# A two-step-longer expert ring, with turned rows kept in the up-projection's PSUM banks and GpSimd's result scatters made to wait for later TensorE steps

## The chip, the cores and the metric

The kernel runs on one NeuronCore of a Trainium2 chip. The metric is the device time of one execution in microseconds (us), as the median of several runs. A profiled execution lasts a little longer than its span: the span goes from the first recorded instruction to the last.

## The reference, cut to what matters

Input `x` is 16 x 256 tokens of 128 values (4096 tokens in all). After a layer norm the kernel adds three things to `x`: a small attention (a softmax over 16 rows, weights shared by heads), a dense feed-forward part, and a mixture of experts. Only the last one is touched here:

```python
logits = xf @ gate_w + gate_b                    # 4096 x 16
top_vals, top_idx = top_k(softmax(logits), 2)    # two experts for each token
h = einsum('td,edh->teh', xf, w1) + b1           # 16 experts, 128 -> 176
g = einsum('td,edh->teh', xf, w3) + b3
y = einsum('teh,ehd,te->td', silu(h) * g, w2, cw) + cw @ b2
```

The kernel computes only the chosen pairs: 8192 rows (4096 tokens, two places each), sorted by expert into slots of 128 rows. At worst that takes 79 slots, and the kernel always runs 79.

## The kernel before, in words

**First part (to about 103 us).** Layer norm, gate, ranks, dense part and attention scores. GpSimd scatters the normalized rows into `xslot`, a DRAM table sorted by expert, with 64 indirect DMAs (line 468). SP starts to load slots from that table into a ring of 20 buffers `RX` in SBUF (line 358); from slot 17 on it first waits until the second half of the rows has been scattered (line 346, called at line 368).

**The expert ring.** The 79 slots go in 40 pairs, p = 0 to 39. All engines run the same loop over p, each with its own order, and only semaphores tie them. For one pair the chain is:

1. TensorE turns the two slots' rows (two transposes, line 1209) into a PSUM bank; the function is `turn_rows`.
2. ScalarE copies the turned rows to `rxh`, rounded (line 985, `upper`), and VectorE computes the rest `rxl` (line 798, `low`).
3. TensorE does the up projections of the pair: two slots by three matmuls of 352 columns (line 1224), into banks `UP_BANK[p % 2]` and the next.
4. ScalarE takes the silu (line 991, `sg`), VectorE multiplies (line 805, `ra`).
5. TensorE turns `ra` back with four transposes, the second transposes (line 1240), into `AT_BANK`; ScalarE copies them to `raT` (line 999).
6. TensorE does the down projections (line 1255, recorded as eight matmuls) into `DN_BANK`; VectorE scales them by the gate weight into `yb` (line 811) and raises `r_y`.
7. GpSimd scatters the pair's two results to `ydram`, in two indirect DMAs (line 478).

Before a scatter of slot j, GpSimd waits for the landing of scatter j - 6 and counts it in `s_land` (lines 415 and 416). SP waits for the landing of scatter j - 20 before it loads slot j into the same buffer (line 357). SP also fetches finished token rows back from `ydram` (line 372): four fetches of 512 KB among the loads of slots 67 to 73 (`FETCH`), and five more when `s_land` reaches certain counts. VectorE adds the fetched rows to `X` (line 827, at the places in `ADD_AT`, four adds a fetch, then lines 852 and 854), and SP and ScalarE store the output (lines 389, 403, 1007, 1011). The store of line 389 comes behind the last fetch in SP's order.

The order of TensorE in step p is: up projections of p, `turn_rows(p + 2)`, second transposes of p - 1, down projections of p - 2. The pair's result is so made two steps behind its up projections. In the first three steps the last dense matmuls stand ahead (`down(6)`, then `down(7)` and `back(6)`, then `back(7)`).

Of the kernel before, what the change touches and what calls it, by code (L numbers as in the profile page):

```python
# [4 lines left out]
ALU = mybir.AluOpType  # L5
# [115 lines left out]
def build(nc, d):  # L121
    ctx = ExitStack()
    with ctx:
# [86 lines left out]
        ra = sS[:, 0].rearrange("p c w -> p (c w)")[:, 0:4 * F].rearrange("p (b w) -> p b w", b=4)  # L210
# [48 lines left out]

        def steps(run, between={}):  # L260

            for p in range(-1, NP + 2):
                if p in between:
                    between[p]()
                run(p)

        def has(p):
            return 0 <= p < NP

        def width(p):  # L270

            return min(2, NS - 2 * p)

        def ups(p, lo, hi):

            return PS[:, UP_BANK[p % 2]:UP_BANK[p % 2] + width(p), lo:hi]

        def x_bank(p):

            return PS[:, X_BANK[p if p < 4 else 4 + p % 2], 0:width(p) * P]  # L280

        def z_bank(g):
            return 5 if g < 2 else 4 if g < NG - 1 else 6
# [200 lines left out]
        def _(dve):  # L484
# [309 lines left out]

            def low(p):
                q, w = 2 * (p % 2), width(p)
                dve.wait_ge(r_xh, p + 1)
                dve.tensor_tensor(rxl[:, q:q + w, :].rearrange("p b e -> p (b e)"), x_bank(p),  # L798
                                  rxh[:, q:q + w, :].rearrange("p b e -> p (b e)").bitcast(F32), ALU.subtract).then_inc(r_xl, 1)

            def run(p):
                if has(p):
                    q, w = 2 * (p % 2), width(p)
                    dve.wait_ge(r_sg, p + 1)
                    dve.tensor_tensor(ra[:, q:q + w, :], sg[:, q:q + w, :], ups(p, F, F2), ALU.mult).then_inc(r_a, 1)  # L805
                if has(p + 2):
                    low(p + 2)
                if has(p - 2):
                    w, v = width(p - 2), 2 * (p - 2) % UN
                    dve.wait_ge(r_dn, p - 1)  # L810
                    dve.tensor_tensor(yb[:, v:v + w, :], PS[:, DN_BANK, 0:w * P].rearrange("p (b e) -> p b e", e=P),  # L811
                                      RX[:, v:v + w, CWT:CWT + 1].to_broadcast([P, w, P]), ALU.mult).then_inc(r_y, 1)

            def dense_six():
# [14 lines left out]
            low(0)  # L829
            for p in range(-1, NP + 2):  # L830
# [27 lines left out]
        def _(act):  # L858
# [122 lines left out]

            def upper(p):
                q, w = 2 * (p % 2), width(p)
                act.wait_ge(r_tp, p + 1)
                act.activation(rxh[:, q:q + w, :].rearrange("p b e -> p (b e)"), x_bank(p), ACT.Copy).then_inc(r_xh, 1)  # L985

            def run(p):
                if has(p):
                    q, w = 2 * (p % 2), width(p)
                    act.wait_ge(r_up, p + 1)  # L990
                    act.activation(sg[:, q:q + w, :], ups(p, 0, F), ACT.Silu).then_inc(r_sg, 1)  # L991
                if has(p + 2):
                    upper(p + 2)
                if has(p - 1):
                    b, w = (p - 1) % 2, width(p - 1)
                    act.wait_ge(r_at, p)
                    if p == 1:
                        act.wait_ge(k_r1, 1)
                    act.activation(raT[0:FH, b, 0:2 * w * P], PS[0:FH, AT_BANK, 0:2 * w * P], ACT.Copy).then_inc(r_att, 1)  # L999

            upper(0)
# [14 lines left out]
        def _(pe):  # L1016
# [183 lines left out]
                return value[j]  # L1200

            def turn_rows(p):
                if 2 <= p <= 4:
                    pe.wait_ge(r_xl, p)
                v = 2 * p
                pe.wait_ge(d_rx[v % UN // 2], 32 * (v // UN) + 16 * width(p))
                for i in range(width(p)):
                    j = v + i
                    ins = pe.transpose(x_bank(p)[:, i * P:(i + 1) * P], RX[:, j % UN, 1:P + 1], ident)  # L1209
                ins.then_inc(r_tp, 1)  # L1210

            def run(p):
                if has(p):
                    q = 2 * (p % 2)
                    if p == 0:
                        pe.wait_ge(s_wl, NW)
                        pe.wait_ge(s_sm, NG * NB)
                        pe.wait_ge(d_bup, 32)
                        pe.wait_ge(l_w2, 16)
                    pe.wait_ge(r_xl, p + 1)  # L1220
                    for i in range(width(p)):
                        e = expert(2 * p + i)
                        for k, (x, w) in enumerate(((rxh, w13h), (rxl, w13h), (rxh, w13l))):
                            ins = pe.matmul(PS[:, UP_BANK[p % 2] + i, 0:F2], x[:, q + i, :], w[:, bass.ds(e, F2)],  # L1224
                                            start=(k == 0), stop=(k == 2))
                    ins.then_inc(r_up, 1)
                    if has(p + 1) and p % 2:
                        read_experts(p + 1)
                if has(p + 2):
                    turn_rows(p + 2)  # L1230
                if has(p - 1):
                    q = 2 * ((p - 1) % 2)
                    pe.wait_ge(r_a, p)
                    if p == 1:
                        pe.wait_ge(s_pr, NG)
                    else:
                        pe.wait_ge(r_att, p - 1)
                    for i in range(width(p - 1)):
                        for k in range(2):
                            ins = pe.transpose(PS[0:FH, AT_BANK, (2 * i + k) * P:(2 * i + k + 1) * P],  # L1240
                                               ra[:, q + i, k * FH:(k + 1) * FH], ident)
                    ins.then_inc(r_at, 1)
                if has(p - 2):
                    b = p % 2
                    if not has(p - 1):
                        pe.wait_ge(r_att, p - 1)
                    if p == 2:
                        pe.wait_ge(s_za, NG)
                    if p > 2:
                        pe.wait_ge(r_y, p - 2)  # L1250
                    for i in range(width(p - 2)):
                        e = value.pop(2 * (p - 2) + i)
                        for k in range(2):
                            n = FH + 1 - k
                            ins = pe.matmul(PS[:, DN_BANK, i * P:(i + 1) * P], raT[0:n, b, (2 * i + k) * P:(2 * i + k + 1) * P],  # L1255
                                            w2b[0:n, k * P:NE * F2][:, bass.ds(e, P)], start=(k == 0), stop=(k == 1))
                    ins.then_inc(r_dn, 1)

            read_experts(0)

# [89 lines left out]
```

## Time and profile before

| what | us |
|---|---|
| median of 3 runs | 225.08 |
| lowest, highest | 222.85, 227.53 |
| profiled execution, its time | 224.74 |
| its span | 222.2 |
| busy in the span: TensorE, GpSimd, VectorE, ScalarE | 203.0, 157.6, 156.7, 102.3 |

The 2.5 us between span and time lie outside of the recorded instructions. A high busy time doesn't by itself tell which engine sets the end: TensorE's matmuls are pipelined and the recorded spans overlap, so that an engine's gaps, and what ended them, are to be read beside it.

### The profile page before, as it was taken

How to read it: one execution, taken by the hardware profiler on the slowest of the kernel's cores; microseconds unless marked ns; L12 is line 12 of the kernel's file. 1: busy time of each engine (PE TensorE's matmuls, PEld its weight loads, DVE VectorE, ACT ScalarE, POOL GpSimd, SP SyncE). 2: the span in 40 equal slices, each digit the busy share in tenths (PEclk: the TensorE clock that was granted, in tenths of full speed). 3: DMA queues.
4: the chain of work that ended last, by engine and by line, in shares of the span. 5: the costliest groups of instructions: out<-in, count | busy, mean ns of one | idle time of the engine just before them, and what ended most of it. 6: DMA issues, size and time to landing. Idle time of an engine off the chain costs nothing.

```text
span 222.2 us, 4103 instructions
## 1 busy us (share of the span) xinstructions
PE 203.0 (91%) x1177; PEld 155.7 (70%) x1177; DVE 156.7 (71%) x422; ACT 102.3 (46%) x228; POOL 157.6 (71%) x169
## 2 busy tenths in 40 slices
PE   7999989998787979999999999999999999699850
PEld 6655564554355534435799999999999999699710
DVE  5999899749995975565678788886544555378770
ACT  2357897522503473455355444554445544244310
POOL 8217767776767777567677777777777777777772
PEclk9999996999999999999999999999999999699996
DMA  5999299911377997311113434334333467834778
GB/s 167 362 343 426 48 198 211 251 53 49 79 177 209 257 284 203 110 40 53 53 53 98 133 94 126 115 102 115 110 110 105 120 179 196 305 91 155 266 254 260
DMA packets 26377, 36.42 MB, mean 164 GB/s; under 512 B 5138, under 2 KB 21394, under 8 KB 26098
## 3 DMA queue, kind: packets, MB, share of 16 engines
q1 hardware_dynamic: 20708, 22.85, 35.3%
q0 software_dynamic: 5104, 12.79, 20.0%
q10 hardware_dynamic: 544, 0.52, 0.7%
q8 instruction: 10, 0.16, 0.3%
q14 instruction: 11, 0.09, 0.2%
HBM read 21.79 MB, written 14.35 MB: 163 GB/s over the span
## 4 chain that ended last, share of the span: by engine, by line
PE 43%; DMA 18%; issue 12%; POOL 11%; DVE 11%; ACT 3%; POOLq 0%; DVEq 0%
DMA ydram<-fw 17%; POOL ydram L478 11%; PE PS L1089 9%; PE PS L1068 6%; PE PS L1069 5%; PE PS L1224 5%; PE PS L1255 4%; PE PS L1056 3%; DVE XR L505 2%; PE PS L1037 2%; PE PS L1240 2%; PE PS L1095 2%; PE PS L1077 2%; PE PS L1078 2%; DVE st L491 1%
## 5 line engine op out<-in xcount | busy, mean ns | idle before, releaser
L478 POOL DMA_INDIRECT ydram<-fw x79 | 77.9, 986 | 24.1 <-issue 16.8
L468 POOL DMA_INDIRECT xslot<-XR,idx x64 | 64.5, 1008 | 25.6 <-issue 17.7
L1255 PE MATMUL PS<-w2b,sS 89*128 (+1 forms) x316 | 42.9, 278 | 1.0 <-DVE fw L811 1.0
L991 ACT ACTIVATE prod<-PS 128x352 f32<-128x352 f32 (+1 forms) x40 | 18.4, 460 | 49.1 <-PE PS L1224 49.1
L1255 PEld LDWEIGHTS PS<-w2b,sS 89*128 89x128 f32 (+1 forms) x316 | 39.3, 194 | 1.4 <-issue 1.4
L805 DVE TENSOR_TENSOR sS<-prod,PS 128x352 f32<-128x352 f32 (+1 forms) x40 | 20.7, 516 | 22.1 <-ACT prod L991 21.0
L1224 PE MATMUL PS<-w13h,rxh 128*128 x79 | 29.4, 373 | 0.0
L1224 PE MATMUL PS<-w13h,rxl 128*128 x79 | 25.6, 324 | 0.0
L1224 PE MATMUL PS<-w13l,rxh 128*128 x79 | 25.6, 324 | 0.0
L1240 PE MATMUL PS<-kc,sS 128*88 128x128 f32 x158 | 24.2, 276 | 0.0
L999 ACT ACTIVATE sS<-PS 88x512 f32<-88x512 f32 (+1 forms) x40 | 23.5, 588 | 1.4 <-issue 0.6
L811 DVE TENSOR_TENSOR fw<-PS,fw 128x256 f32<-128x256 f32 (+1 forms) x40 | 16.8, 421 | 10.1 <-PE PS L1255 9.7
L1089 PE MATMUL PS<-sS,sw 128*128 128x512 f32 (+1 forms) x48 | 23.7, 632 | 0.0
L898 ACT ACTIVATE sS<-PS,kc 128x512 f32<-128x512 f32 (+1 forms) x18 | 12.2, 685 | 21.7 <-PE PS L1069 21.6
L1068 PE MATMUL PS<-xnT,sw 128*128 128x512 f32 (+1 forms) x36 | 18.8, 604 | 1.4 <-DVE sS L657 1.4
L1069 PE MATMUL PS<-xnT,sw 128*128 128x512 f32 (+1 forms) x36 | 18.4, 592 | 0.0
L1240 PEld LDWEIGHTS PS<-kc,sS 128*88 128x88 f32 x158 | 18.0, 124 | 0.2
L798 DVE TENSOR_TENSOR rxl<-PS,rxh 128x256 fp32r<-128x256 f32 (+1 forms) x40 | 16.5, 415 | 1.7 <-ACT rxh L985 1.7
L1089 PEld LDWEIGHTS PS<-sS,sw 128*128 128x128 f32 (+1 forms) x48 | 9.4, 204 | 10.9 <-issue 10.4
L1209 PE MATMUL PS<-kc,fw 128*128 128x128 f32 x79 | 15.2, 275 | 2.0 <-DMA fw<-xslot 1.8
L657 DVE SCALAR_TENSOR_TENSOR sS<-PS,kc,sS 128x512 f32<-128x512 f32 (+1 forms) x18 | 13.2, 745 | 4.8 <-ACT sS L898 4.8
L985 ACT ACTIVATE rxh<-PS 128x256 fp32r<-128x256 f32 (+1 forms) x40 | 14.9, 375 | 1.8 <-PE PS L1209 1.8
(149 smaller groups left out, 320.3 us busy)
## 6 DMA issues: line engine op xcount, KB each, us to landing
fw<-xslot SPq DMA_DIRECT2D x79, 72.0 KB, 2.0
fw<-wdram SPq DMA_DIRECT2D x1, 2816.0 KB, 10.1
fw<-in_w POOLq DMA_DIRECT2D x1, 2816.0 KB, 17.8
X<-in_x SPq DMA_DIRECT2D x8, 256.0 KB, 6.0
XR<-ydram SPq DMA_DIRECT2D x4, 512.0 KB, 4.3
w2b<-in_w SPq DMA_DIRECT2D x1, 1536.0 KB, 14.0
xnT<-ydram SPq DMA_DIRECT2D x3, 512.0 KB, 4.1
out<-X SPq DMA_DIRECT2D x5, 256.0 KB, 3.9
```

The costliest lines, as they stand in the source:

```text
L468: pool.indirect_dma_start(xslot, bass.IndirectOffsetOnAxis(ap=idx[:, k, t:t + 1], axis=0), XR[:, t, :], None).then_inc(d_sc[k][h][q], 16)
L478: pool.indirect_dma_start(ydram, bass.IndirectOffsetOnAxis(ap=RX[:, v, TOK:TOK + 1].bitcast(I32), axis=0), yb[:, v, :], None).then_inc(d_y ...
L805: dve.tensor_tensor(ra[:, q:q + w, :], sg[:, q:q + w, :], ups(p, F, F2), ALU.mult).then_inc(r_a, 1)
L811: dve.tensor_tensor(yb[:, v:v + w, :], PS[:, DN_BANK, 0:w * P].rearrange("p (b e) -> p b e", e=P), RX[:, v:v + w, CWT:CWT + 1].to_broadcas ...
L991: act.activation(sg[:, q:q + w, :], ups(p, 0, F), ACT.Silu).then_inc(r_sg, 1)
L999: act.activation(raT[0:FH, b, 0:2 * w * P], PS[0:FH, AT_BANK, 0:2 * w * P], ACT.Copy).then_inc(r_att, 1)
L1068: pe.matmul(PS[0:m, k, :], sw1[:, f:f + m], xv, start=True, stop=True)
L1069: pe.matmul(PS[0:m, 2 + k, :], sw3[:, f:f + m], xv, start=True, stop=True).then_inc(s_up, 1)
L1089: ins = pe.matmul(PS[:, z_bank(g), :], sw2[0:k, c, :], sS[0:k, b, c, :], start=(c == 0), stop=(c == NB - 1))
L1224: ins = pe.matmul(PS[:, UP_BANK[p % 2] + i, 0:F2], x[:, q + i, :], w[:, bass.ds(e, F2)], start=(k == 0), stop=(k == 2))
L1240: ins = pe.transpose(PS[0:FH, AT_BANK, (2 * i + k) * P:(2 * i + k + 1) * P], ra[:, q + i, k * FH:(k + 1) * FH], ident)
L1255: ins = pe.matmul(PS[:, DN_BANK, i * P:(i + 1) * P], raT[0:n, b, (2 * i + k) * P:(2 * i + k + 1) * P], w2b[0:n, k * P:NE * F2][:, bass.ds( ...
```

## The change

The ring becomes two steps longer. In step p TensorE now does: up projections of p, `turn_rows(p + 2)`, down projections of p - 4, second transposes of p - 2. The turned rows of pair p + 2 go into columns 352 to 479 of the two up banks that pair p has just been written to (pairs 0 and 1 go to banks 5 and 7). The banks that come free make the second transposes and the down projections double buffered. `r_up` of step p is raised after the turned rows of p + 2, and ScalarE copies these before it takes the silu of p; `low` follows `ra` on VectorE with no wait of its own. `ra` gets six places for four. All loops run four steps beyond the last pair for two, and the adds of fetched rows stand two steps later in the loop. GpSimd waits before the first scatter of pair p for the second transposes of pair p + 2, and before the second one for the up projections of pair p + 5.

```diff
-X_BANK, AT_BANK, DN_BANK = (2, 5, 5, 5, 5, 6), 7, 4
+X_COL, AT_BANK, DN_BANK = F2, (5, 7), (6, 4)
-ADD_AT = tuple(range(64, 84))
+ADD_AT = tuple(range(68, 88))
-            for p in range(-1, NP + 2):
+            for p in range(NP + 4):
 def x_bank(p):
-            return PS[:, X_BANK[p if p < 4 else 4 + p % 2], 0:width(p) * P]
+            if p < 2:
+                return PS[:, AT_BANK[p], 0:2 * P].rearrange("p (b e) -> p b e", e=P)
+            return PS[:, UP_BANK[p % 2]:UP_BANK[p % 2] + width(p), X_COL:X_COL + P]
 # GpSimd
+                    if j == 2 * p:
+                        pool.wait_ge(r_at, min(p + 3, NP))
+                    else:
+                        pool.wait_ge(r_up, min(p + 6, NP))
                     pool.indirect_dma_start(ydram, ...)
 # VectorE, in step p (ra, then low(p + 2), then)
-                if has(p - 2):
-                    dve.wait_ge(r_dn, p - 1)
+                if has(p - 4):
+                    dve.wait_ge(r_dn, p - 3)
 # ScalarE, in step p
                     act.wait_ge(r_up, p + 1)
+                    if has(p + 2):
+                        upper(p + 2)
                     act.activation(sg[:, q:q + w, :], ups(p, 0, F), ACT.Silu).then_inc(r_sg, 1)
-                if has(p + 2):
-                    upper(p + 2)
-                if has(p - 1):
-                    act.wait_ge(r_at, p)
+                if has(p - 2):
+                    act.wait_ge(r_at, p - 1)
 # TensorE, in step p, behind the up projections
-                    ins.then_inc(r_up, 1)
-                if has(p + 2):
-                    turn_rows(p + 2)
-                if has(p - 1):
-                    ... second transposes of p - 1
-                if has(p - 2):
-                    ... down projections of p - 2
+                    if has(p + 2):
+                        ins = turn_rows(p + 2)
+                    ins.then_inc(r_up, 1)
+                if has(p - 4):
+                    pe.wait_ge(r_att, p - 3)
+                    if p > 5:
+                        pe.wait_ge(r_y, p - 5)
+                    ... down projections of p - 4
+                if has(p - 2):
+                    pe.wait_ge(r_a, p - 1)
+                    ... second transposes of p - 2
 # TensorE, ahead of the loop
-            turn_rows(0)
+            turn_rows(0).then_inc(r_tp, 1)
+            pe.wait_ge(s_pr, NG)
+            turn_rows(1).then_inc(r_tp, 1)
```

## Rows read from the trace of the kernel before

**Rows 1.** The page's costliest groups, columns as on the page: GpSimd's result scatters.

```profile
L478 POOL DMA_INDIRECT ydram<-fw x79 | 77.9, 986 | 24.1 <-issue 16.8
```

**Rows 2.** Timeline of GpSimd: start us, us, engine, line, what, idle before it.

```profile
116.78 0.97 POOL L478 DMA_INDIRECT ydram<-fw  x1 [0.30 <-issue]
...
124.65 0.97 POOL L478 DMA_INDIRECT ydram<-fw  x1 [0.30 <-issue]
...
201.63 0.97 POOL L478 DMA_INDIRECT ydram<-fw  x1 [0.30 <-issue]
...
217.47 0.97 POOL L478 DMA_INDIRECT ydram<-fw  x1 [0.30 <-issue]
```

**Rows 3.** Timeline of one step of the ring: TensorE, ScalarE and VectorE.

```profile
152.67 0.41 PE L1224 MATMUL PS<-w13h,rxh 128*128 x1
...
152.95 0.42 DVE L811 TENSOR_TENSOR fw<-PS,fw 128x256 f32<-128x256 f32 x1 [0.20 <-PE PS L1255]
...
153.71 0.38 PE L1209 MATMUL PS<-kc,fw 128*128 128x128 f32 x2
153.91 0.46 ACT L991 ACTIVATE prod<-PS 128x352 f32<-128x352 f32 x1 [1.26 <-PE PS L1224]
...
154.27 0.38 ACT L985 ACTIVATE rxh<-PS 128x256 fp32r<-128x256 f32 x1
...
154.41 0.52 DVE L805 TENSOR_TENSOR sS<-prod,PS 128x352 f32<-128x352 f32 x1 [1.04 <-ACT prod L991]
154.57 0.59 ACT L999 ACTIVATE sS<-PS 88x512 f32<-88x512 f32 x1
154.85 0.42 DVE L798 TENSOR_TENSOR rxl<-PS,rxh 128x256 fp32r<-128x256 f32 x1
155.18 0.41 PE L1224 MATMUL PS<-w13h,rxh 128*128 x1
```

**Rows 4.** Timelines: VectorE's result of pair 3; TensorE's turned rows of pair 8.

```profile
120.20 0.42 DVE L811 TENSOR_TENSOR fw<-PS,fw 128x256 f32<-128x256 f32 x1 [0.20 <-PE PS L1255]
```

```profile
120.96 0.42 PE L1209 MATMUL PS<-kc,fw 128*128 128x128 f32 x2
```

**Rows 5.** Timeline of a VectorE copy that GpSimd waits for, and of GpSimd's next scatter.

```profile
94.22 0.17 DVE L640 COPY XR<-alt 128x8 f32<-128x8 f32 x1
```

```profile
95.25 0.97 POOL L468 DMA_INDIRECT xslot<-XR,idx  x1 [2.46 <-DVE XR L640]
```

**Rows 6.** Timeline of SP: the load of slot 17.

```profile
119.11 0.33 SPq L358 DMA_DIRECT2D fw<-xslot  x1
```

**Rows 7.** Line 358 from 150 to 175 us: time from a load's issue to its landing.

```profile
DMA to landing us min/median/max: 1.9/1.9/1.9
```

**Rows 8.** Timelines: second load of pairs 24 and 34; TensorE's transposes of these pairs.

```profile
157.57 0.33 SPq L358 DMA_DIRECT2D fw<-xslot  x1
...
184.14 0.33 SPq L358 DMA_DIRECT2D fw<-xslot  x1
```

```profile
161.25 0.38 PE L1209 MATMUL PS<-kc,fw 128*128 128x128 f32 x2
...
186.37 0.38 PE L1209 MATMUL PS<-kc,fw 128*128 128x128 f32 x2
```

**Rows 9.** Timeline of TensorE: turned rows of pair 35, up projections of pairs 35 and 38.

```profile
190.82 0.53 PE L1209 MATMUL PS<-kc,fw 128*128 128x128 f32 x2 [1.78 <-DMA fw<-xslot]
...
196.48 0.41 PE L1224 MATMUL PS<-w13h,rxh 128*128 x1
...
203.89 0.41 PE L1224 MATMUL PS<-w13h,rxh 128*128 x1
```

**Rows 10.** Stretches: busy us of PE, PEld, DVE, ACT, POOL; granted clock, DMA share, GB/s.

```profile
191.00:194.50 3.50, 3.50 (x17) 3.44 (x17) 0.98 (x3) 0.97 (x2) 2.89 (x3) 0.51 0.80 279
```

**Rows 11.** Timeline of SP: the last fetch of finished rows.

```profile
211.61 0.32 SPq L372 DMA_DIRECT2D xnT<-ydram  x1
```

**Rows 12.** Timeline of TensorE at the end of the ring: the last pair's down projections.

```profile
210.66 0.68 PE L1255 MATMUL PS<-w2b,sS 89*128 x4 [0.70 <-DVE fw L811]
```

More of the change, by code:

```diff
@@ L796, in low @@
                 q, w = 2 * (p % 2), width(p)
-                dve.wait_ge(r_xh, p + 1)
-                dve.tensor_tensor(rxl[:, q:q + w, :].rearrange("p b e -> p (b e)"), x_bank(p),
-                                  rxh[:, q:q + w, :].rearrange("p b e -> p (b e)").bitcast(F32), ALU.subtract).then_inc(r_xl, 1)
+                dve.tensor_tensor(rxl[:, q:q + w, :], x_bank(p), rxh[:, q:q + w, :].bitcast(F32), ALU.subtract).then_inc(r_xl, 1)
             def run(p):
                 if has(p):
-                    q, w = 2 * (p % 2), width(p)
+                    q, k, w = 2 * (p % 2), 2 * (p % 3), width(p)
                     dve.wait_ge(r_sg, p + 1)
-                    dve.tensor_tensor(ra[:, q:q + w, :], sg[:, q:q + w, :], ups(p, F, F2), ALU.mult).then_inc(r_a, 1)
+                    dve.tensor_tensor(ra[:, k:k + w, :], sg[:, q:q + w, :], ups(p, F, F2), ALU.mult).then_inc(r_a, 1)
                 if has(p + 2):
                     low(p + 2)
-                if has(p - 2):
-                    w, v = width(p - 2), 2 * (p - 2) % UN
-                    dve.wait_ge(r_dn, p - 1)
-                    dve.tensor_tensor(yb[:, v:v + w, :], PS[:, DN_BANK, 0:w * P].rearrange("p (b e) -> p b e", e=P),
+                if has(p - 4):
+                    w, v = width(p - 4), 2 * (p - 4) % UN
+                    dve.wait_ge(r_dn, p - 3)
+                    dve.tensor_tensor(yb[:, v:v + w, :], PS[:, DN_BANK[p % 2], 0:w * P].rearrange("p (b e) -> p b e", e=P),
                                       RX[:, v:v + w, CWT:CWT + 1].to_broadcast([P, w, P]), ALU.mult).then_inc(r_y, 1)
@@ L827, in add_rows @@
                 dve.tensor_tensor(o, rows, o, ALU.add).then_inc(s_l2 if k else s_l1, 1)
-            low(0)
-            for p in range(-1, NP + 2):
+            for p in range(2):
+                dve.wait_ge(r_xh, p + 1)
+                low(p)
+            for p in range(NP + 4):
                 if p == 0:
@@ L983, in upper @@
                 q, w = 2 * (p % 2), width(p)
-                act.wait_ge(r_tp, p + 1)
-                act.activation(rxh[:, q:q + w, :].rearrange("p b e -> p (b e)"), x_bank(p), ACT.Copy).then_inc(r_xh, 1)
+                return act.activation(rxh[:, q:q + w, :], x_bank(p), ACT.Copy)
             def run(p):
@@ L990, in run @@
                     act.wait_ge(r_up, p + 1)
+                    if has(p + 2):
+                        upper(p + 2)
                     act.activation(sg[:, q:q + w, :], ups(p, 0, F), ACT.Silu).then_inc(r_sg, 1)
-                if has(p + 2):
-                    upper(p + 2)
-                if has(p - 1):
-                    b, w = (p - 1) % 2, width(p - 1)
-                    act.wait_ge(r_at, p)
-                    if p == 1:
+                if has(p - 2):
+                    b, w = p % 2, width(p - 2)
+                    act.wait_ge(r_at, p - 1)
+                    if p == 2:
                         act.wait_ge(k_r1, 1)
-                    act.activation(raT[0:FH, b, 0:2 * w * P], PS[0:FH, AT_BANK, 0:2 * w * P], ACT.Copy).then_inc(r_att, 1)
-            upper(0)
+                    act.activation(raT[0:FH, b, 0:2 * w * P], PS[0:FH, AT_BANK[b], 0:2 * w * P], ACT.Copy).then_inc(r_att, 1)
+            for p in range(2):
+                act.wait_ge(r_tp, p + 1)
+                upper(p).then_inc(r_xh, 1)
             steps(run, {0: lambda: z_copy(6), 1: lambda: z_copy(7)})
@@ L1207, in turn_rows @@
                 for i in range(width(p)):
-                    j = v + i
-                    ins = pe.transpose(x_bank(p)[:, i * P:(i + 1) * P], RX[:, j % UN, 1:P + 1], ident)
-                ins.then_inc(r_tp, 1)
+                    ins = pe.transpose(x_bank(p)[:, i, :], RX[:, (v + i) % UN, 1:P + 1], ident)
+                return ins
             def run(p):
@@ L1225, in run @@
                                             start=(k == 0), stop=(k == 2))
-                    ins.then_inc(r_up, 1)
                     if has(p + 1) and p % 2:
                         read_experts(p + 1)
-                if has(p + 2):
-                    turn_rows(p + 2)
-                if has(p - 1):
[L1232 to L1238, printed above, removed]
-                        for k in range(2):
-                            ins = pe.transpose(PS[0:FH, AT_BANK, (2 * i + k) * P:(2 * i + k + 1) * P],
+                    if has(p + 2):
+                        ins = turn_rows(p + 2)
@@ new lines, in run @@
+                    ins.then_inc(r_up, 1)
+                if has(p - 4):
+                    b = p % 2
+                    pe.wait_ge(r_att, p - 3)
+                    if p == 4:
+                        pe.wait_ge(s_za, NG)
+                    if p > 5:
+                        pe.wait_ge(r_y, p - 5)
+                    for i in range(width(p - 4)):
+                        e = value.pop(2 * (p - 4) + i)
+                        for k in range(2):
+                            n = FH + 1 - k
+                            ins = pe.matmul(PS[:, DN_BANK[b], i * P:(i + 1) * P], raT[0:n, b, (2 * i + k) * P:(2 * i + k + 1) * P],
+                                            w2b[0:n, k * P:NE * F2][:, bass.ds(e, P)], start=(k == 0), stop=(k == 1))
+                    ins.then_inc(r_dn, 1)
@@ L1241, in run @@
+                if has(p - 2):
+                    q = 2 * ((p - 2) % 3)
+                    pe.wait_ge(r_a, p - 1)
+                    for i in range(width(p - 2)):
+                        for k in range(2):
+                            ins = pe.transpose(PS[0:FH, AT_BANK[p % 2], (2 * i + k) * P:(2 * i + k + 1) * P],
                                                ra[:, q + i, k * FH:(k + 1) * FH], ident)
                     ins.then_inc(r_at, 1)
-                if has(p - 2):
[L1244 to L1257, printed above, removed]
```

4 lines of the change are left out of this document (1 added, 3 removed).

## The prediction, made before the change was run

> **What bounds the kernel now.** I read the page's groups first, then GpSimd's timeline, then one step of the ring on the other engines, and last the loads. The page shows 79 result scatters with 77.9 us of work [rows 1]. Their timeline shows more: each takes 0.97 us, the next one starts 0.30 us after it, and I found no longer gap in GpSimd's rows from the first result scatter at 116.78 to the last at 217.47 [rows 2]. The reader should see two things there. The 0.30 us stand before every scatter, waited for or not, so 0.97 + 0.30 = 1.27 us is one scatter's price. And GpSimd never ran dry, so it sets the end: 79 x 1.27 = 100.3 us of the 101.7 us that the row times span (217.47 + 0.97 - 116.78). TensorE looks fuller on the page, but its step is 155.18 - 152.67 = 2.51 us [rows 3], against 2.54 us for two scatters. It is a near second, and it has a lead. The result of pair 3 is ready at 120.20 + 0.42 = 120.62 [rows 4], and the seventh scatter, which is that pair's first, starts at 124.65 [rows 2]: **a lead of 4.03 us**. What the change must be asked is what it does to this lead.
>
> **The change: when a result is ready.** U(p) is the start of pair p's up projections. Now the result of a pair ends 152.95 + 0.42 - 152.67 = 0.70 us behind the third U after its own [rows 3]: U(p + 3) + 0.70. After the change it is made in step p + 4 as VectorE's third piece of work. From the rows of a step [rows 3]: turned rows end 153.71 + 0.38 - 152.67 = 1.42 after U; ScalarE's copy starts 0.04 later (the distance from the silu's end at 154.37 to VectorE's start); the silu 0.30 behind that (154.57 - 154.27, two of its operations in a row): 1.76. The product starts 0.50 after the silu (154.41 - 153.91), `low` 0.44 after the product (154.85 - 154.41), the result 0.34 after `low` (its 0.42 less the 0.08 by which the product and `low` overlap), and takes 0.42: 1.76 + 0.50 + 0.44 + 0.34 + 0.42 = 3.46. So U(p + 4) + 3.46, which is U(p + 5) + 0.95. Results come 2 x 2.51 + 0.25 = **5.27 us later** than now, if U stays.
>
> Of the 0.25 us a part is the order on ScalarE, copy ahead of silu: 0.30 us. The copy and the product of pair p read the same PSUM bank. The Trainium skill, "PSUM — Partial Sum Buffer", section "PSUM bank collisions raise a hardware error", says that two engines must never touch one bank and quadrant at once. By it the copy can't be moved behind the silu, beside the product, and the 0.30 stays; were the order free, the first term below would be 1.8 for 2.1. No run here shows such a collision.
>
> **Does U stay?** Up to step 6 TensorE is spared two rounds of second transposes and down projections, 155.18 - 153.71 - 0.22 = 1.25 us each (0.22 is my estimate for issuing the two turned rows, from the 0.20 between their start and the silu's). It comes to the turned rows of pair 8 up to 2.5 us sooner than at 120.96 [rows 4]. But these need slot 17, whose load is issued at 119.11, when the first part's rows have landed [rows 6], and takes 1.9 [rows 7]: 121.0. Now the two times meet to a tenth; after the change TensorE waits there and goes on at the same moment. What follows in the step is the same work in another order, so U(7) and all later ones stay. The head start is lost.
>
> **First term, the lead runs out.** A scatter can't start before its result, and the nearest row for an idle GpSimd is 95.25 - (94.22 + 0.17) = 0.86 from VectorE's end to the scatter [rows 5]. The bound below is 0. I take 0.86, since the waits at 94 also stood in instructions of their own ahead of the scatter. Lateness from pair 3 on: 5.27 - 4.03 + 0.86 = **2.1 us** (from 1.24). GpSimd is then fed just in time and gains nothing back, since its 1.27 is the longer beat.
>
> **GpSimd's two new waits** I cost at nothing. The second transposes of pair p + 2 end in step p + 4 before its result does: 1.25 us of work behind turned rows that end at 1.42, some 2.7 after U against 3.46. The up projections of p + 5 raise their count at U(p + 5) + 1.42; the pair's first scatter starts at U(p + 5) + 0.95 + 0.86 = 1.81, and the second 1.27 behind it. The cover is the late result itself. If it were gone, the following scatters, the landing counts and through them SP's loads and fetches would queue behind the wait, for at most the step by which the up projections are late, and the next pair's result would be late by that anyhow.
>
> **Second term, the loads.** SP loads a buffer again when its old result has landed, so loads move with GpSimd. TensorE doesn't. Pair 24, behind a late landing, has 161.25 - (157.57 + 1.9) = 1.78 us to spare [rows 7, 8]; 2.1 later it is 0.3 short. TensorE then waits 0.3, and the results with it. 2.54 against 2.51 a pair brings such waits back. I take **0.5** in all until the fetches (0 to 1.0): GpSimd and its loads are then 2.6 late, TensorE 0.5.
>
> **Third term, the fetches.** In the stretch of the four large fetches loads are slow. Now TensorE stands once, 1.78 us before the turned rows of pair 35 at 190.82 [rows 9], and GpSimd doesn't notice, since the lead covers it. After: pair 34's second load lands at 184.14 + 2.6 + 1.9 = 188.6, and TensorE, due at 186.37 + 0.5, waits 1.8 [rows 8]. Pair 35 lands at 190.82 + 2.6 = 193.4, and TensorE, due at 188.6 + 2.51, waits 2.3 more. From here its times are those of now plus 2.6 (the slow stretch after the stall is in both). U(38) = 203.89 + 2.6 = 206.5 [rows 9], the result of pair 33 is ready at 207.45, and its first scatter, the 67th, starts at 208.3 with the 0.86; now it starts at 201.63 [rows 2]. That is **6.7 us late in all, 4.1 of it here**. Results of the last six pairs then come faster than GpSimd takes them.
>
> **The end and small edits.** The last fetch is held until the count of landed scatters allows it (211.61) [rows 11], and the stores stand behind it; both move with GpSimd, so I carry 6.7 to the end. Double-buffered down projections free the last ones of a 0.70 us wait [rows 12]; worth nothing, as GpSimd is behind by then. The adds of fetched rows stand two steps later, when the fetched rows are later too: nothing. The extra `ra` places, the deleted waits of `low` and the two added short steps lie beside GpSimd: nothing; without that cover 1.25 us for each short step.
>
> **Sum**, on the profiled execution: 224.74 + 2.1 + 0.5 + 4.1 = 231.4. The median of the runs is 0.34 above the profiled one, so 231.8.
>
> **Rivals.** (A) *The head start pays.* If TensorE gets past pair 8's turned rows 2.1 us or more earlier (before 118.9), results are at most 5.27 - 2.1 later, and with 0.86 still inside the lead of 4.03. No scatter waits, and the time stays at 225, not slower. For it: the 2.5 us that TensorE is spared. Against it: slot 17's load at 119.11. Chance 0.10. (B) *The fetches stay hidden.* Loads and scatters spread by the lateness could land sooner, as the fetches then meet fewer of them; then terms one and two alone remain, 1.2 to 2.6: 226.3 to 227.7, middle 227. Chance 0.20. (C) *The forecast*, 229 to 233.5; with 0 for the 0.86, the first term is 1.24, the second 0, and the 67th scatter starts at 203.89 + 1.24 + 0.95 = 206.1, 4.45 late: 229.5. Chance 0.50. (D) *The clock falls at pair 8 too.* After the stall at 190.82 the granted clock was 0.51 for 3.5 us, the 1.2 GHz level [rows 10]; from pair 35's turned rows to its up projections went 196.48 - 190.82 = 5.66 us, where two steps less 1.04 are 3.98 [rows 3, 9]. That is 1.7 us on every later U: 233.5, up to 235 if it happens once more. The stall at pair 8 would be about as long. Chance 0.17. [...] (E) *Faster by over 2%*, 4.5 us: 0.03. From 116.78 on 79 scatters at 1.27 end at 217.1, and now they end at 218.4, so 1.3 us is all that a better fed GpSimd could win.
>
> **Numbers.** The likeliest is C, 231.8. The range goes from 226.5, so that most of B is inside, to 235 for D. Outside are A, E and little of B and D: under 0.2. About 2% is what a measurement of this kernel can tell from no change, with runs from 222.85 to 227.53; the line is 229.6. Slower: most of C (0.44) and D, 0.61. Same: A, B and the rest of C, 0.36. Faster 0.03.
>
> **What the new profile would show.** An idle of 1.5 to 2.2 us before pair 8's turned rows, ended by a load, at about 121. The result of pair p 0.95 behind U(p + 5). GpSimd's seventh scatter at 126 to 127, with gaps over 0.30 near the start. Two stalls of TensorE of about 2 us at pairs 34 and 35, then gaps on GpSimd, and the 67th scatter near 208. Wrong would be: GpSimd's rows without gaps (A), gaps at the start alone (B), a clock of 0.5 after 121 (D), or scatters that wait although their result has long been ready, in which case the two new waits, which I cost at nothing, would be the cause.

## The result, and the profile after

| | before | after |
|---|---|---|
| median, us (10 executions each, same chip) | 223.72 | 230.51 |
| lowest, highest | 220.57, 227.78 | 227.21, 234.56 |
| ratio, 95% interval | | 1.0279 (1.0205 to 1.0354) |
| profiled execution, its time | 224.74 | 231.85 |
| its span | 222.2 | 230.1 |
| first result scatter starts | 116.78 | 119.72 |
| from it to the start of the last one | 100.69 | 106.16 |

The changed kernel is 6.8 us slower by the medians, 6.2 by the ratio. Here and in the experiments a ratio goes by the fast executions alone (those within 1.5% of the fastest of their kernel), a median by all of them. The 7.1 us between the two profiled executions are made of 5.5 us in the stretch of the result scatters, 2.9 us by which that stretch begins later, and 1.3 us given back behind it: the end of the span follows the last scatter 0.5 us sooner, and the time outside of the span is 0.8 us shorter. Only the 5.5 lie in the ring; where the 2.9 belong is taken up with the last two experiments.

The page's group of result scatters and their timeline in the kernel after (lines have moved: the scatter is L484, the result L815, the turned rows L1213, the up projections L1228, the second transposes L1254, the load of a slot L360). They answer to [rows 1, 2]:

```profile
L484 POOL DMA_INDIRECT ydram<-fw x79 | 76.8, 972 | 30.6 <-issue 19.9
```

```profile
119.72 0.97 POOL L484 DMA_INDIRECT ydram<-fw  x1 [0.30 <-issue]
...
123.73 0.97 POOL L484 DMA_INDIRECT ydram<-fw  x1 [0.50 <-PE PS L1213]
126.16 0.97 POOL L484 DMA_INDIRECT ydram<-fw  x1 [1.46 <-DVE fw L815]
127.84 0.97 POOL L484 DMA_INDIRECT ydram<-fw  x1 [0.72 <-PE PS L1213]
130.38 0.97 POOL L484 DMA_INDIRECT ydram<-fw  x1 [1.57 <-DVE fw L815]
...
179.55 0.97 POOL L484 DMA_INDIRECT ydram<-fw  x1 [1.14 <-DVE fw L815]
...
195.82 0.96 POOL L484 DMA_INDIRECT ydram<-fw  x1 [1.28 <-DVE fw L815]
197.81 0.97 POOL L484 DMA_INDIRECT ydram<-fw  x1 [1.03 <-PE PS L1213]
200.03 0.97 POOL L484 DMA_INDIRECT ydram<-fw  x1 [1.25 <-DVE fw L815]
...
210.41 0.97 POOL L484 DMA_INDIRECT ydram<-fw  x1 [0.30 <-issue]
...
225.88 0.97 POOL L484 DMA_INDIRECT ydram<-fw  x1 [0.30 <-issue]
```

A scatter still costs 0.97 us and the 0.30 behind it, but GpSimd now runs dry in eight places, in three groups. Counting only what is over the 0.30: 0.20 + 1.16 + 0.42 + 1.27 = 3.05 at the start, 0.84 at 179, and 0.98 + 0.73 + 0.95 = 2.66 at the fetches, 6.55 together. The page's group gives back 1.1 of it (77.9 - 76.8: the few scatters that take longer than 0.97 were shorter), which leaves the 5.5. The seventh scatter starts 10.66 us behind the first (7.87 before), the 67th 90.69 (84.85 before): 2.8 and 5.8 us later.

TensorE at pair 8, and at pairs 34 and 35, which answers to [rows 4, 9]:

```profile
123.01 0.44 PE L1213 MATMUL PS<-kc,fw 128*128 128x128 f32 x2 [1.96 <-DMA fw<-xslot]
...
142.29 0.38 PE L1213 MATMUL PS<-kc,fw 128*128 128x128 f32 x2
...
192.57 0.44 PE L1213 MATMUL PS<-kc,fw 128*128 128x128 f32 x2 [0.98 <-DMA fw<-xslot]
196.77 0.44 PE L1213 MATMUL PS<-kc,fw 128*128 128x128 f32 x2 [1.47 <-DMA fw<-xslot]
...
208.27 0.41 PE L1228 MATMUL PS<-w13h,rxh 128*128 x1
```

The row at 123.01 is pair 8: TensorE stood 1.96 us for slot 17's load, and the head start was lost there. The results of pairs 3 and 10 on VectorE (the row at 142.29 is the turned rows of pair 15, two steps ahead of the latter), SP's load of slots 17 and 18 and its last fetch ([rows 6, 11]):

```profile
129.15 0.41 DVE L815 TENSOR_TENSOR fw<-PS,fw 128x256 f32<-128x256 f32 x1
...
146.76 0.41 DVE L815 TENSOR_TENSOR fw<-PS,fw 128x256 f32<-128x256 f32 x1
```

```profile
121.08 0.86 SPq L360 DMA_DIRECT2D fw<-xslot  x2
...
220.12 0.32 SPq L374 DMA_DIRECT2D xnT<-ydram  x1
```

And the granted clock (seventh figure behind the stretch, after the busy times of PE, PEld, DVE, ACT and POOL and the length), behind the stall at pair 8 and behind those at the fetches ([rows 10] is the same view of before):

```profile
124.00:127.40 3.40, 3.40 (x17) 3.25 (x16) 1.94 (x5) 0.82 (x2) 1.66 (x2) 0.50 0.36 102
...
193.00:200.00 7.00, 5.53 (x45) 5.22 (x44) 2.37 (x6) 2.90 (x7) 3.17 (x4) 1.00 0.93 304
```

The reader should see where the slow stretch stands in this pair of profiles. Before, TensorE ran at the 1.2 GHz level behind its stall at the fetches, and not at pair 8. Now it does so at pair 8 for 3.4 us, and has its full clock at the fetches. The second pair of profiles (e11, e12) shows the first half of this again and not the second.

### The profile page after: what moved, and what is told of

It is laid out like the page before. It is cut to its first block, busy times and chain, and to the rows that moved or that the text cites. A ratio compares the mean times of both kernels' runs of the same rounds, so it can differ in the third digit from the quotient of the medians.

```text
span 230.1 us, 4102 instructions
## 1 busy us (share of the span) xinstructions
PE 204.8 (89%) x1177; PEld 156.5 (68%) x1177; DVE 153.3 (67%) x422; ACT 104.8 (46%) x228; POOL 157.0 (68%) x169
## 4 chain that ended last, share of the span: by engine, by line
PE 35%; POOL 18%; issue 17%; DMA 13%; DVE 9%; ACT 5%; SPq 0%; POOLq 0%; DVEq 0%
POOL ydram L484 15%; PE PS L1096 8%; DMA ydram<-fw 6%; PE PS L1075 6%; PE PS L1076 5%; DMA fw<-xslot 4%; PE PS L1063 3%; POOL xslot L470 3%; PE PS L1044 3%; PE PS L1084 2%; PE PS L1085 2%; PE PS L1032 1%; PE PS L1102 1%; DMA X<-in_x 1%; PE PS L1228 1%
## 5 line engine op out<-in xcount | busy, mean ns | idle before, releaser
L484 POOL DMA_INDIRECT ydram<-fw x79 | 76.8, 972 | 30.6 <-issue 19.9
L1246 PE MATMUL PS<-w2b,sS 89*128 (+1 forms) x316 | 41.9, 275 | 0.0
L1246 PEld LDWEIGHTS PS<-w2b,sS 89*128 89x128 f32 (+1 forms) x316 | 38.6, 191 | 0.0
L1228 PE MATMUL PS<-w13h,rxh 128*128 x79 | 29.6, 374 | 0.0
L1228 PE MATMUL PS<-w13l,rxh 128*128 x79 | 25.9, 327 | 0.0
L1228 PE MATMUL PS<-w13h,rxl 128*128 x79 | 25.8, 326 | 0.0
L1254 PE MATMUL PS<-kc,sS 128*88 128x128 f32 x158 | 24.3, 276 | 0.0
L1075 PE MATMUL PS<-xnT,sw 128*128 128x512 f32 (+1 forms) x36 | 19.7, 629 | 1.4 <-DVE sS L663 1.4
L1213 PE MATMUL PS<-kc,fw 128*128 128x128 f32 x79 | 15.5, 279 | 5.8 <-DMA fw<-xslot 5.6
L1076 PE MATMUL PS<-xnT,sw 128*128 128x512 f32 (+1 forms) x36 | 18.4, 592 | 0.0
L1254 PEld LDWEIGHTS PS<-kc,sS 128*88 128x88 f32 x158 | 18.2, 124 | 0.1
L815 DVE TENSOR_TENSOR fw<-PS,fw 128x256 f32<-128x256 f32 (+1 forms) x40 | 16.5, 412 | 0.4 <-PE PS L1246 0.2
```

The source lines that it names most:

```text
L1075: pe.matmul(PS[0:m, k, :], sw1[:, f:f + m], xv, start=True, stop=True)
L1076: pe.matmul(PS[0:m, 2 + k, :], sw3[:, f:f + m], xv, start=True, stop=True).then_inc(s_up, 1)
L1246: ins = pe.matmul(PS[:, DN_BANK[b], i * P:(i + 1) * P], raT[0:n, b, (2 * i + k) * P:(2 * i + k + 1) * P], w2b[0:n, k * P:NE * F2][:, bass. ...
L1254: ins = pe.transpose(PS[0:FH, AT_BANK[p % 2], (2 * i + k) * P:(2 * i + k + 1) * P], ra[:, q + i, k * FH:(k + 1) * FH], ident)
```

## The experiments

The theory on trial: results come two ring steps later, the head start that would make up for it is lost at slot 17's load, and so GpSimd's lead is gone; the fetches then show what the lead had hidden. Against it stood that GpSimd's new waits hold the scatters (W), and that the new order or the shared banks slow TensorE (S). Each ratio is to the kernel before, timed on the same chip. "Ring" is the time from the start of the first result scatter to the start of the last: 100.69 before, 106.16 after.

**e1_no_gpsimd_waits.** The kernel after without GpSimd's new waits:

```diff
-                    if j == 2 * p:
-                        pool.wait_ge(r_at, min(p + 3, NP))
-                    else:
-                        pool.wait_ge(r_up, min(p + 6, NP))
```

> The changed kernel without GpSimd's two new waits. Theory L (the lead): a result comes two steps later than GpSimd's lead allows, and the two waits are met while the result is still outstanding, so they cost nothing: ratio 1.028 to the kernel before, within its interval (1.020 to 1.035), and the pair's first scatters near the start still stand 0.8 us behind VectorE's result. Rival W (the waits): they hold the scatters themselves: ratio 1.00 to 1.01.

Measured: 1.0324 (1.0247 to 1.0402), 232.74 us; ring 106.30. GpSimd's timeline of this kernel, from the first result scatter on:

```profile
120.87 0.97 POOL L480 DMA_INDIRECT ydram<-fw  x1 [0.30 <-issue]
...
124.68 0.97 POOL L480 DMA_INDIRECT ydram<-fw  x1 [0.30 <-issue]
127.57 0.97 POOL L480 DMA_INDIRECT ydram<-fw  x1 [1.92 <-DVE fw L811]
128.84 0.96 POOL L480 DMA_INDIRECT ydram<-fw  x1 [0.30 <-issue]
132.20 0.97 POOL L480 DMA_INDIRECT ydram<-fw  x1 [2.39 <-DVE fw L811]
```

The idle times at the start are fewer and longer, and all end with a result: 1.62 + 2.09 = 3.71 over the 0.30, no less than the 3.05 of the kernel after. A second scatter that isn't held goes out earlier, and GpSimd then stands for the next pair's result instead. W falls.

**e2_results_two_steps_later and e3_results_one_step_later.** The kernel before, with a pair's scatters held until the result two pairs on (e2) or one pair on (e3) is there, so that results are late by 5.0 or 2.5 us for GpSimd and no step of another engine is changed:

```diff
-                pool.wait_ge(r_y, p + 1)
+                pool.wait_ge(r_y, min(p + 3, NP))     # e3: min(p + 2, NP)
```

> The kernel before, its ring and banks untouched; GpSimd alone takes pair p's results when those of pair p + 2 are ready, two steps (5.02 us) later. Theory L: lateness alone does it, 5.02 - 4.03 + 0.8 = 1.8 us at the start, then the loads and fetches: 5 to 6.3 us in all, ratio 1.022 to 1.028. Rival S (the step: bank sharing, copy ahead of the silu, another order on TensorE make the steps slower): ratio 1.00, since no step is changed.

> As the run before, but one step (2.51 us) later. Theory L: inside the lead (4.03 less 0.8), so no loss at the start; at the fetches some 1.8 us of lead are left against a stall of 1.8 us and 1.7 us of slow clock: 0.7 to 2.5 us, ratio 1.003 to 1.011. A cost in proportion to the lateness would give half of the two-step run, 1.011 to 1.014. Rival S: 1.00.

Measured: e2 1.0155 (1.0087 to 1.0223), 228.32 us, ring 104.82; e3 0.9983 (0.9932 to 1.0035), 223.95 us, ring 100.71 with no idle time over 0.30. So the cost has a threshold between the two, as a lead of 4.03 us asks: a lateness of 2.5 is free, one of 5.0 isn't. That e3 would lose a little at the fetches was expected and not seen, and e2 cost less than expected (1.022 to 1.028). In e2 the losses behind the first scatter are small at the start (0.26 + 0.52, TensorE doesn't stall at pair 8) and most of it is lost at the fetches. The first scatter itself is held, too, 1.60 us over the 0.30, which "ring" doesn't count. GpSimd's timeline, TensorE's turned rows and the stretch behind them:

```profile
117.37 0.97 POOL L478 DMA_INDIRECT ydram<-fw  x1 [1.90 <-DVE fw L811]
...
192.43 0.97 POOL L478 DMA_INDIRECT ydram<-fw  x1 [2.91 <-DVE fw L811]
...
195.86 0.97 POOL L478 DMA_INDIRECT ydram<-fw  x1 [1.19 <-DVE fw L811]
```

```profile
188.69 0.44 PE L1209 MATMUL PS<-kc,fw 128*128 128x128 f32 x2 [1.98 <-DMA fw<-xslot]
```

```profile
189.60:193.00 3.40, 3.40 (x16) 3.22 (x15) 1.59 (x4) 0.64 (x2) 0.57 (x1) 0.50 1.01 334
```

Here the slow clock stands at the fetches, as in the first profile of the kernel before, and they cost 2.61 + 0.89 = 3.5 us, against 2.7 in the kernel after. By the ratio, late results alone make a bit over half of the slowdown (1.55% of 2.79%); what makes up the rest, e4 and e6 ask.

**e4_slot17_early and e10_before_slot17_early.** The kernel after (e4) and the kernel before (e10) with the loads of slots 17 to 19, and the wait ahead of them, put in front of SP's wait for the second half of the landed rows, behind which they stood (with these inputs the first half fills them):

```diff
             for u in range(FULL):
                 load(u, u, None)
+            sp.wait_ge(s_wh, KEPT + 1)
+            sp.wait_ge(s_wl, KEPT + 1)
+            for u in range(FULL, UN):
+                load(u, u, None)
...
-            sp.wait_ge(s_wh, KEPT + 1)
-            sp.wait_ge(s_wl, KEPT + 1)
-            for u in range(FULL, UN):
-                load(u, u, None)
```

> The changed kernel with slots 17 to 19 loaded ahead of the wait for the second half of the rows (for these inputs the first 24 slots are filled from the first half alone). Theory L with the anchor at pair 8: no wait of about 2 us there, no slow clock behind it, TensorE 2 us ahead, the start's loss falls from 2.8 to under 1 us, the rest stays: 3 to 4.5 us in all, ratio 1.013 to 1.020. If pair 8 is not the anchor, or rivals W or S hold: ratio 1.028.

> The kernel before with slots 17 to 19 loaded early, the control of that edit. Theory L: GpSimd is fed anyway, ratio 0.995 to 1.003, first to last result scatter 100.5 to 101. If the early loads gain by themselves: 0.985.

Measured: e4 1.0152 (1.0085 to 1.022), 227.64 us, ring 102.37; e10 1.0027 (0.9983 to 1.007), 224.4 us, ring 100.79. So the edit by itself does nothing, and on top of the change it halves the loss. TensorE and GpSimd in e4:

```profile
117.38 0.38 PE L1213 MATMUL PS<-kc,fw 128*128 128x128 f32 x2
...
189.57 0.44 PE L1213 MATMUL PS<-kc,fw 128*128 128x128 f32 x2 [1.53 <-DMA fw<-xslot]
```

```profile
116.21 0.96 POOL L484 DMA_INDIRECT ydram<-fw  x1 [0.31 <-issue]
...
188.56 0.97 POOL L484 DMA_INDIRECT ydram<-fw  x1 [0.91 <-DVE fw L815]
190.61 0.96 POOL L484 DMA_INDIRECT ydram<-fw  x1 [1.09 <-PE PS L1213]
192.83 0.97 POOL L484 DMA_INDIRECT ydram<-fw  x1 [1.25 <-DVE fw L815]
...
218.58 0.97 POOL L484 DMA_INDIRECT ydram<-fw  x1 [0.30 <-issue]
```

Pair 8 is turned at 117.38 without a wait, 1.17 us behind the first result scatter (3.29 in the kernel after), the clock doesn't fall, and no scatter waits at the start. The idle times at the fetches stay, 0.61 + 0.79 + 0.95 = 2.35. This is the head start that rival A spoke of, and at the start of the ring it does pay once the load is out of its way.

**e5_before_with_waits.** The kernel before with GpSimd's two waits (the four lines of e1, added):

> The kernel before with nothing but GpSimd's two new waits. In this ring the up projections of p + 5 end 1.23 us into their step, while the pair's second scatter now starts 0.98 us into it. Theory L: the waits spend the lead as late results do; 0.5 us late from the start and, at the fetches, up projections that are 3.4 us late hold the scatters 2.8 us: 3 to 4 us, ratio 1.012 to 1.018. So they cost nothing only where the result is late anyway. If the waits cost nothing at all: 1.00.

Measured: 1.0232 (1.017 to 1.0294), 228.03 us, above what was expected; ring 102.06. Two of the second scatters of a pair:

```profile
119.08 0.97 POOL L482 DMA_INDIRECT ydram<-fw  x1 [1.15 <-PE PS L1228]
...
193.91 0.96 POOL L482 DMA_INDIRECT ydram<-fw  x1 [1.23 <-PE PS L1228]
```

So the waits do bite where results aren't late: here the up projections five pairs on end after the result, and each such wait is GpSimd's own loss. The profile shows 1.4 us of it in the ring, in the shortest of the executions (225.22), which is 0.6% of the kernel before; the rest of the 2.3% isn't in that execution and stays unexplained.

**e6_after_no_early_fetches and e7_before_no_early_fetches.** The kernel after (e6) and before (e7) without the four fetches among the loads and their 16 adds:

```diff
-FETCH = {67: (0,), 69: (1,), 71: (2,), 73: (3,)}
+FETCH = {}
...
-                    if at // 2 == p:
+                    if at // 2 == p and n >= 16:
```

> The changed kernel without the four 512 KB fetches among the loads and without their 16 of the 20 adds in the loop (so a part of the expert sums is left out of the output). Theory L: no stalls of TensorE at pairs 33 to 35 and no GpSimd gaps there; the start's loss stays (about 3 us of gaps): ratio to the kernel before 1.014 to 1.021. If the fetches aren't the cause of the later gaps: 1.028.

> The same taken from the kernel before (the same part left out of the output), as the control. Theory L: GpSimd has no gaps to lose, so ratio 0.995 to 1.002; the TensorE stall of 1.8 us goes and changes nothing. If the fetches cost by their traffic alone, it gains as much as the changed kernel does, 0.987 to 0.990.

Measured: e6 1.0236 (1.0176 to 1.0296), 228.49 us, ring 103.45; e7 1.0093 (1.0032 to 1.0154), 226.54 us, ring 100.02. In e6 GpSimd's rows from 184 to 202 stand 0.30 or 0.31 apart, all of them: the third group of idle times belongs to the fetches. The first group stays. Its rows, and TensorE's at pair 8:

```profile
124.18 0.97 POOL L484 DMA_INDIRECT ydram<-fw  x1 [1.80 <-PE PS L1254]
...
128.06 0.97 POOL L484 DMA_INDIRECT ydram<-fw  x1 [1.57 <-DVE fw L815]
```

```profile
120.70 0.44 PE L1213 MATMUL PS<-kc,fw 128*128 128x128 f32 x2 [2.52 <-DMA fw<-xslot]
```

Both ratios are above what was expected, and for e7 that is a miss, though its ring is 0.7 us shorter than that of the kernel before and its profiled execution took 223.5. TensorE's mean granted clock, on record for every execution, places most of it. At 0.972 or more, four executions of e7 took 223.50 to 223.73 us, 0.4 above the mean (223.19) of 13 of the kernel before. At 0.968 or less, eight of e7 took 225.71 to 228.37, and ten of the kernel before 226.12 to 229.31. So e7 isn't shown to be slower at a like clock; whether its edit makes the lower clock more frequent (8 of 12 against 10 of 23), so few executions don't tell. Against that control e6 is 1.0236 / 1.0093 = 1.014, which carries the same doubt; that the third group belongs to the fetches rests on the timeline.

**e8_ring_one_step_longer.** The kernel after with the ring one step longer instead of two, the new order and banks kept, no waits on GpSimd:

```diff
...
-            for p in range(NP + 4):
+            for p in range(NP + 3):
...
-                if has(p - 4):
+                if has(p - 3):
...
-                if has(p - 2):
+                if has(p - 1):
...
```

> The changed kernel with a ring one step longer than before in place of two (same banks, copy ahead of the silu; down projections of p - 3 and second transposes of p - 1 in step p), without GpSimd's two waits. Results come 2.76 us later than before. Theory L: inside the lead of 4.03 less 0.8, so no gaps at the start, little at the fetches: ratio 0.998 to 1.010. Rival S (bank sharing and order cost by themselves): near the changed kernel, 1.02 to 1.03.

Measured: 1.0055 (1.0011 to 1.0099), 225.08 us, ring 100.48. Its stalls, and the stretch behind the second one:

```profile
121.95 0.44 PE L1209 MATMUL PS<-kc,fw 128*128 128x128 f32 x2 [1.39 <-DMA fw<-xslot]
...
192.03 0.44 PE L1209 MATMUL PS<-kc,fw 128*128 128x128 f32 x2 [1.99 <-DMA fw<-xslot]
```

```profile
192.00:195.40 3.40, 3.37 (x28) 3.35 (x29) 1.94 (x5) 1.71 (x5) 2.05 (x3) 1.00 0.82 286
```

TensorE stalls in the same places, and GpSimd runs dry once, 0.54 us over the 0.30. With the new order and the shared banks the ring is no longer than before and the run 0.5% slower, so S falls as the main cause; TensorE's step in the kernel after is 2.51 us as before, too (turned rows of pairs 15 and 16 at 142.29 and 144.80). It is the second step that costs.

**e9_slot17_early_no_fetches.** The kernel after with the edits of e4 and e6 together:

> The changed kernel with both places mended: slots 17 to 19 loaded early, and the four early fetches with their 16 adds left out (a part of the expert sums is missing in the output). Theory L: pair 8 and the fetches are all there is, so GpSimd's gaps sum to 0 to 0.8 us, first to last result scatter 100 to 101.3 us as in the kernel before, ratio 1.000 to 1.007. If the longer ring or its banks cost anything beside: gaps over 1.5 us, ratio 1.010 or more.

Measured: 1.0172 (1.0086 to 1.0258), 226.79 us; ring 100.97. In the ring the two edits together take away 5.2 of the 5.5 us, and leave 0.3 us over the kernel before and 0.9 over e7 (100.02). GpSimd's idle times are 1.4 over the 0.30, more than expected; one of the three ends with a late result, the others with nothing that the profile shows. The ratio is a miss, on the side that stood for a further cost of the longer ring. It is in part one of the clock: three of the six executions had 0.955 to 0.960 and took 226.98 to 228.13 us, as the kernel before did at 0.955 to 0.958 (227.25 to 227.96, six executions). The other three, at 0.969 to 0.980, took 225.10 to 226.60, on the mean 2.8 above the kernel before (221.67 to 224.18 at 0.976 to 0.983). No profile shows where these 2.8 us lie, so they stay open.

**e11_after_again and e12_before_again.** Both kernels unchanged, for a second profile of each:

> The changed kernel once more, to see where its time beyond the ring lies. Theory L: all of the loss is between the first and the last result scatter, 106 us against 100.7, and what stands ahead of the first one (119.7 against 116.8 us in the first profiles) is chance of the single execution, 116 to 121 whatever the kernel: ratio 1.022 to 1.033. If the first part is longer in the changed kernel by itself: again 119 to 121.

> The kernel before as a kernel of its own against itself: ratio 0.995 to 1.005, first to last result scatter 100.5 to 101, first result scatter at 116 to 121 if that is chance, at 117 if it belongs to the kernel.

Measured: e11 1.0295 (1.0232 to 1.0358), 230.6 us, ring 106.72; e12 1.0042 (0.9984 to 1.0101), 224.77 us, ring 99.78. First GpSimd in e11, then its pair 8, then GpSimd in e12:

```profile
116.39 0.97 POOL L484 DMA_INDIRECT ydram<-fw  x1 [0.30 <-issue]
...
127.76 0.96 POOL L484 DMA_INDIRECT ydram<-fw  x1 [1.57 <-DVE fw L815]
...
223.11 0.97 POOL L484 DMA_INDIRECT ydram<-fw  x1 [0.31 <-issue]
```

```profile
120.39 0.44 PE L1213 MATMUL PS<-kc,fw 128*128 128x128 f32 x2 [2.66 <-DMA fw<-xslot]
```

```profile
119.00 0.97 POOL L478 DMA_INDIRECT ydram<-fw  x1 [0.30 <-issue]
...
218.78 0.97 POOL L478 DMA_INDIRECT ydram<-fw  x1 [0.30 <-issue]
```

This time the kernel after reaches its first result scatter 2.6 us sooner than the kernel before. So the 2.9 us by which it was later in the first pair of profiles is no work of the change. It goes with TensorE's clock ahead of the ring, the first 116 us (granted clock again the seventh figure; before, after, e11, e12):

```profile
0.00:116.00 116.00, 107.85 (x452) 63.97 (x453) 89.14 (x260) 56.85 (x120) 79.28 (x90) 0.99 0.62 174
```

```profile
0.00:116.00 116.00, 107.39 (x433) 62.94 (x434) 87.91 (x256) 56.18 (x119) 77.40 (x88) 0.96 0.62 172
```

```profile
0.00:116.00 116.00, 107.58 (x460) 64.39 (x461) 90.73 (x263) 57.97 (x124) 80.73 (x90) 0.99 0.62 174
```

```profile
0.00:116.00 116.00, 107.81 (x435) 63.44 (x436) 87.64 (x255) 55.91 (x118) 77.19 (x88) 0.96 0.63 172
```

Of all 14 profiles, of either kernel and of the experiments, the ten with 0.99 have the first result scatter at 116.21 to 117.99, the four with 0.96 at 119.00 to 120.87. Like with like, the spans differ by 227.3 - 222.2 = 5.1 us (e11 and before) and 230.1 - 222.9 = 7.2 (after and e12). The ring is 5.5 us longer in one pair of profiles and 6.9 in the other, 6.2 on the mean; the ratios, 1.0279 and 1.0295, are 6.2 and 6.6 us.

The fetches in e12 answer to the slow stretch of [rows 9, 10]. TensorE stands there once, for 0.25 us, ahead of pair 36's turned rows, and its granted clock is 1.00 throughout:

```profile
192.10 0.44 PE L1209 MATMUL PS<-kc,fw 128*128 128x128 f32 x2 [0.25 <-DMA fw<-xslot]
```

So the long stall and the slow stretch at the fetches belong to one execution of the kernel before, and not to the kernel. In the kernel after, the stall at pair 8 and half clock behind it stand in both profiles, and in those of e1 and e6.

No run gave a version that beats both kernels: e3, at 0.9983, is not different from before. The span ends 3.9 to 4.7 us behind the start of the last of the 79 scatters in all 14 profiles, and none of these edits makes a scatter cheaper.

## Why the prediction was right

**What bounds the kernel, and the lead of 4.03 us.** Right. Scatters held for 2.5 us cost nothing (e3), for 5.0 us they cost 1.55% (e2).

**Results 5.27 us later.** Right: the result of pair 10 ends at 146.76 + 0.41 = 147.17 and the up projections of pair 15 start at 146.27, so U(p + 5) + 0.90 for the 0.95 forecast. The scatter behind a result that GpSimd waits for starts 130.38 - 129.15 - 0.41 = 0.82 us after it, for the 0.86 taken from [rows 5].

**The head start is lost at pair 8.** Right, with an idle of 1.96 us ended by slot 17's load, and shown by e4, where an earlier load took away this stall and with it all of the first group of GpSimd's idle times. At the start of the ring rival A was held off by that one load; its unchanged time would not have come even so, since e4 still loses 2.35 us at the fetches.

**First term, 2.1 us.** Mis-sized: the seventh scatter is 2.8 us late in the profile after and 3.5 in e11 (11.37 behind the first, against 7.87). What was left out is the granted clock behind the stall, which was rival D's mechanism; a clock of 0.5 after 121 was named as a sign against the forecast, and it came. From the turned rows of pair 8 to the seventh scatter goes 130.38 - 123.01 = 7.37 us, and 7.38, 7.36 and 7.37 in e1, e6 and e11, each with a stall ahead. At full clock the same way goes 147.17 - 142.29 = 4.88 to pair 10's result and 0.82 more to a scatter that waits for it, 5.70. The slow clock costs 1.67 us, against the 1.7 worked out for D. Without it the first term would be 1.1 to 1.8, somewhat under the 2.1, since slot 17's load came a little sooner behind the first scatter (1.36 us in the profile after and 1.93 in e11, issued at 118.32, against 2.33 at 119.11 of [rows 6]).

**GpSimd's two waits, nothing.** Right here (e1), and for the reason given: the late result is their cover. e5 shows the price without that cover, 2.3% on the kernel before, of which the profile places 1.4 us.

**Second term, 0.5 us.** 0.84 in the profile after, at 179; in e11 four smaller idle times that sum to 1.2. It is mis-sized within its own bounds in the one and just over them in the other.

**Third term, 4.1 us.** Mis-sized: 2.7 us in the profile after, 2.3 in e4 and e11. The step that failed is "the slow stretch after the stall is in both". From the turned rows of pair 35 to the up projections of pair 38 went 203.89 - 190.82 = 13.07 us before [rows 9], at the 1.2 GHz level for 3.5 us of it [rows 10]; after, it goes 208.27 - 196.77 = 11.50. The stalls are 0.98 and 1.47 us instead of 1.8 and 2.3, and the clock stays at 1.00. The 1.57 us that this gives back are about the excess of the third term, 1.4. What was carried over was the slow stretch of one execution: e12 hasn't got it, and neither have after, e1 and e11 at their fetches. In e2, where the clock does fall, the fetches cost 3.5. That it is the fetches is shown by e6, in which these idle times are gone; rival B falls.

**The sum.** The two errors cancel: a slow stretch that came behind pair 8 was left out, and one that didn't come at the fetches was left in. D's chance and price were worked out as an addition to the forecast, and with the other stretch gone the sum held: 6.7 us forecast for the 67th scatter, 5.8 in one pair of profiles and 7.2 in the other (91.32 in e11, 84.16 in e12, behind the first). The terms were off by 0.3 to 1.8 us each, and the sum was better than its terms by luck.

**The clock behind a stall.** Behind 1.96 us of waiting for slot 17 at pair 8 the granted clock was 0.50; behind 1.47 us at pair 35, and behind 1.99 us in e8, it was 1.00. So waiting for a DMA is not enough to forecast the fall, and a stall's length alone isn't either. The Trainium skill, "TensorE: Matmul & The Clock Gate", section "HAM oscillation — how this bites in real kernels", tells of a kernel in which each wait for a DMA, drawn as 3 to 5 us, is followed by a slow start of the next work. The traces here show such a fall behind a shorter one (1.96 us, 0.50).

**The end.** The double-buffered down projections and the moved adds changed nothing that can be told from the profile; the last fetch moved from 211.61 [rows 11] to 220.12 with GpSimd, as carried.

## What to carry to other kernels

Before a pipeline is made longer, subtract the added latency from the lead that its last engine's queue has over its feed, and ask of the head start that should pay for it which transfer it will run into; here one load, issued at a fixed event, decided about half of the loss. Price a stall together with the stretch behind it, with the slow clock and without, and take a second profile of the old kernel before a slow stretch of it goes into a sum: it may be that of one execution. A wait that is free because something else is later can cost where that something isn't late (e5), so try it on the faster kernel too.

## What the runs showed that was not expected

- **Stalls of nearly the same length leave different clocks.** Idle times of TensorE ahead of turned rows, and the granted clock behind them: 1.78 us, 0.51 (before, at the fetches); 1.96, 0.50 (after, pair 8); 1.98, 0.50 (e2); but 1.39, 1.00 and 1.99, 1.00 (e8), and 1.47, 1.00 (after, pair 35).
- **The price of a slow stretch is steady.** Behind pair 8, 3.4 us at the 1.2 GHz level made the way of a result 1.67 us longer, the same to 0.02 us in four profiles of three kernels; behind the fetches of the kernel before it was the 1.7 of the prediction.
- **The part ahead of the ring shifts with the clock.** The first result scatter starts at 116.78 and 119.00 in two profiles of the kernel before, and at 119.72 and 116.39 in two of the kernel after, 2 to 3 us in either direction and as large as half of the effect that was looked for. In stretches of 1 us, the late two have some 10 us at the 1.2 GHz level ahead of the ring and the early two some 3.4; no run asked what makes the difference. A single pair of profiles must be compared from a common event inside of each.
- **Taking 2 MB of fetches away didn't shorten the run** (e7, 1.0093), though the ring got 0.7 us shorter; at a like clock it is 0.4 us from the kernel before.
